# Four row buffers and gathers five tiles ahead in the expert stage of a layer with attention and experts

**Profile.** One profiled execution on the slowest core, in us unless ns is written; L12 is line 12 of the kernel. 1 busy time (PEld: TensorE's weight loads), 2 busy tenths in 40 slices (PEclk: granted clock), 3 DMA queues, 4 the chain that ended last, 5 costly groups with the idle time before them and its releaser, 6 DMA issues. The chain is left out here.

```text
span 2016.9 us, 34853 instructions
## 1 busy us (share of the span) xinstructions
PE 1911.5 (95%) x11900; PEld 1595.1 (79%) x11901; DVE 890.3 (44%) x1586; ACT 534.6 (27%) x899; POOL 512.6 (25%) x613
## 2 busy tenths in 40 slices
PE   7999998999999978999999999999989999999997
PEld 5777776777777756888888888888879888989996
DVE  5775767676676674652121212222132333323321
ACT  3232222322222233311111111111132333323332
POOL 2341322314040400016530000000004444444443
PEclk9999999999999998999999999999999999999999
DMA  5021111121121233211020101011035555444443
GB/s 161 27 70 60 62 55 55 54 67 61 57 65 54 70 119 116 89 63 40 25 65 1 62 0 62 0 63 65 33 132 106 117 109 116 88 102 78 77 77 58
DMA packets 70854, 140.26 MB, mean 70 GB/s; under 512 B 16258, under 2 KB 17154, under 8 KB 70626
## 3 DMA queue, kind: packets, MB, share of 16 engines
q1 hardware_dynamic: 52770, 101.47, 15.0%
q0 software_dynamic: 17984, 37.38, 10.7%
HBM read 86.05 MB, written 52.83 MB: 69 GB/s over the span
## 5 line engine op out<-in xcount | busy, mean ns | idle before, releaser
L947 PE MATMUL pt<-xb_hi,s_hi 128*128 128x512 f32 x704 | 275.2, 391 | 6.9 <-DVE s_lo L1106 6.9
L948 PE MATMUL pt<-xb_lo,s_hi 128*128 128x512 f32 x704 | 274.9, 390 | 0.0
L949 PE MATMUL pt<-xb_hi,s_lo 128*128 128x512 f32 x704 | 274.7, 390 | 0.0
L1122 DVE TENSOR_TENSOR hidden<-hidden,pt 128x512 f32<-128x512 f32 x88 | 60.5, 688 | 451.0 <-ACT hidden L893 450.9
L1335 PE MATMUL pu<-e_hi,xgT_hi 128*128 (+1 forms) x568 | 192.7, 339 | 3.1 <-DVE xgT_lo L1415 3.1
L893 ACT ACTIVATE hidden<-pt 128x512 f32<-128x512 f32 x88 | 52.6, 598 | 509.9 <-PE pt L949 509.9
L1337 PE MATMUL pu<-e_hi,xgT_lo 128*128 (+1 forms) x568 | 186.6, 329 | 0.0
L1336 PE MATMUL pu<-e_lo,xgT_hi 128*128 (+1 forms) x568 | 185.6, 327 | 0.0
L947 PEld LDWEIGHTS pt<-xb_hi,s_hi 128*128 128x128 f32 x704 | 132.8, 189 | 34.6 <-issue 7.0
L1430 DVE TENSOR_TENSOR e_hT_lo<-pu,e_hT_hi 128x384 fp32r<-128x384 f32 x71 | 39.5, 557 | 263.9 <-ACT e_hT_hi L1312 263.9
L949 PEld LDWEIGHTS pt<-xb_hi,s_lo 128*128 128x128 f32 x704 | 132.7, 188 | 27.7
(11 more groups left out here) (226 smaller groups left out, 3995.6 us busy)
## 6 DMA issues: line engine op xcount, KB each, us to landing
e_raw<-in_expert_w SPq DMA_DIRECT2D x14, 704.0 KB, 4.8
big<-in_shared_w SPq DMA_DIRECT2D x11, 768.0 KB, 4.4
x<-in_x SPq DMA_DIRECT2D x32, 256.0 KB, 3.0
x_rows<-x SPq DMA_DIRECT2D x32, 256.0 KB, 2.1
xf_rows<-xf SPq DMA_DIRECT2D x32, 256.0 KB, 2.0
xf_T<-xfT SPq DMA_DIRECT2D x32, 256.0 KB, 2.0
rows<-xf_T SPq DMA_DIRECT2D x32, 256.0 KB, 4.2
x1s<-x_rows SPq DMA_DIRECT2D x32, 256.0 KB, 5.1
```

Source lines behind the costliest of these rows:

```text
L947: pe.matmul(out, lh, rh, start=first, stop=False)
L948: pe.matmul(out, lh, rl, start=False, stop=False)
L949: return pe.matmul(out, ll, rh, start=False, stop=last)
L1122: v.tensor_tensor(hid[j][:], hid[j][:], F2[j][:], ALU.mult).then_inc(s_h, 1)
```

**Starting point.**

| what | value |
|---|---|
| time, median of 3 runs (lowest to highest) | 2016.89 us (2016.29 to 2018.3) |
| span of the profiled execution | 2016.9 us |
| TensorE busy, whole span | 1911.5 us (95%) |
| TensorE busy from 1540 to 1560 us | 20.00 of 20 us, granted clock 1.00 |
| TensorE busy from 1560 to 1580 us | 16.79 of 20 us, granted clock 1.00 |
| TensorE busy from 1580 to 1600 us | 19.74 of 20 us, granted clock 0.91 |
| gathers of the expert loop (L1261) | 69, 997 ns of GpSimd each |
| scatters (L1274) | 71, 1600 ns of GpSimd each, 4.9 us to landing |

**Task.**

```python
# n = 4096, c = 512, E = 8, TOPK = 2, F_MOE = 352
router = xf @ gate_w.T
probs = softmax(router, axis=1)
top_p, top_i = top_k(probs, TOPK)
combine = zeros((n, E)).at[arange(n)[:, None], top_i].set(top_p)
h1 = einsum('nc,efc->enf', xf, expert_fc1)
h2 = einsum('nc,efc->enf', xf, expert_fc2)
h = silu(h1) * h2
out_e = einsum('enf,ecf->enc', h, expert_proj)
y = einsum('ne,enc->nc', combine, out_e)
...
y = y + sigmoid(xf @ shared_gate_w.T) * shared
```

**Change tried.** The expert stage uses all four row buffers that were already allocated, with four index columns and four gather semaphores. The shared stage issues the first four gathers instead of two, and GpSimd's body for tile t issues the gather of tile t+5. The loop body has four tiles, with four tiles unrolled ahead of the loop and seven behind it (before: four and three). All other buffers stay at two and are picked by `r % 2`; the rest of the diff is that renaming.

```diff
-PAIRS = (TILES + 1) // 2
+XGS = 4
+QUADS = TILES // XGS
...
-                for i in range(2):
+                for i in range(XGS):
                     nc.gpsimd.tensor_copy(keep["gix"][i][:], keep["table"][:, i, 0:1]).then_inc(keep["s_gix"], 1)
...
-        xg = keep["rows"][0:2]
+        xg = keep["rows"]
...
-        def at(ii, p, per=1, c=0):
-
-            return ii * (2 * per) + (per * p + c)
+        def at(k, r, per=1, c=0):
+
+            return k * (XGS * per) + (per * r + c)
...
-            for ii in (0, 1):
-                body(ii, 0)
-                body(ii, 1)
-            with eng.Fori(2, PAIRS - 2) as ii:
-                body(ii, 0)
-                body(ii, 1)
-            for t in range(2 * (PAIRS - 2), TILES):
-                body(t // 2, t % 2)
-
-        def after(ii, p, n):
-
-            ii, p = ii + (p + n) // 2, (p + n) % 2
-            return None if isinstance(ii, int) and 2 * ii + p >= TILES else (ii, p)
-
-        def is_first(ii, p):
-            return isinstance(ii, int) and ii == 0 and p == 0
+            for r in range(XGS):
+                body(0, r)
+            with eng.Fori(1, QUADS - 1) as k:
+                for r in range(XGS):
+                    body(k, r)
+            for t in range(XGS * (QUADS - 1), TILES):
+                body(t // XGS, t % XGS)
+
+        def after(k, r, n):
+
+            k, r = k + (r + n) // XGS, (r + n) % XGS
+            return None if isinstance(k, int) and XGS * k + r >= TILES else (k, r)
...
-                def gather(ii, p):
-                    positive(pool, s_tx, at(ii, p, 1, -1))
-                    positive(pool, s_g[p], ii * 16)
-                    nc.gpsimd.tensor_copy(gix[p][:], toks[:, bass.ds(at(ii, p, 2), 1)]).then_inc(s_gix, 1)
-                    pool.wait_ge(s_gix, at(ii, p, 1, 1))
+                def gather(k, r):
+                    positive(pool, s_tx, at(k, r, 1, 1 - XGS))
+                    positive(pool, s_g[r], k * 16)
+                    nc.gpsimd.tensor_copy(gix[r][:], toks[:, bass.ds(at(k, r, 2), 1)]).then_inc(s_gix, 1)
+                    pool.wait_ge(s_gix, at(k, r, 1, 1))
                     pool.sem_inc(s_issue, 1)
-                    nc.gpsimd.indirect_dma_start(out=xg[p][:], out_offset=None, in_=a["xf"],
-                                                 in_offset=bass.IndirectOffsetOnAxis(ap=gix[p][:], axis=0))\
-                      .then_inc(s_g[p], 16)
-
-                def body(ii, p):
-                    if (nxt := after(ii, p, 3)) is not None:
+                    nc.gpsimd.indirect_dma_start(out=xg[r][:], out_offset=None, in_=a["xf"],
+                                                 in_offset=bass.IndirectOffsetOnAxis(ap=gix[r][:], axis=0))\
+                      .then_inc(s_g[r], 16)
+
+                def body(k, r):
+                    if (nxt := after(k, r, XGS + 1)) is not None:
                         gather(*nxt)
 
-                    positive(pool, s_add, at(ii, p, 16))
-                    nc.gpsimd.tensor_copy(six[p][:], toks[:, bass.ds(at(ii, p, 2), 1)]).then_inc(s_six, 1)
-                    pool.wait_ge(s_six, at(ii, p, 1, 1))
-                    pool.wait_ge(s_yo, at(ii, p, 1, 1))
+                    positive(pool, s_add, at(k, r, 16))
+                    nc.gpsimd.tensor_copy(six[r % 2][:], toks[:, bass.ds(at(k, r, 2), 1)]).then_inc(s_six, 1)
+                    pool.wait_ge(s_six, at(k, r, 1, 1))
+                    pool.wait_ge(s_yo, at(k, r, 1, 1))
                     pool.sem_inc(s_issue, 1)
-                    nc.gpsimd.indirect_dma_start(out=a["out"], out_offset=bass.IndirectOffsetOnAxis(ap=six[p][:], axis=0),
-                                                 in_=y[p][:], in_offset=None, compute_op=ALU.add).then_inc(s_add, 16)
+                    nc.gpsimd.indirect_dma_start(out=a["out"], out_offset=bass.IndirectOffsetOnAxis(ap=six[r % 2][:], axis=0),
+                                                 in_=y[r % 2][:], in_offset=None, compute_op=ALU.add).then_inc(s_add, 16)
...
-                def turn_x(ii, p):
-                    pe.wait_ge(s_g[p], ii * 16 + 16)
-                    positive(pe, s_xlo, at(ii, p))
+                def turn_x(k, r):
+                    pe.wait_ge(s_g[r], k * 16 + 16)
+                    positive(pe, s_xlo, at(k, r))
                     for c in range(KD):
-                        mm = pe.transpose(TX[:, c * P:(c + 1) * P], xg[p][:, c * P:(c + 1) * P], ident[:])
+                        mm = pe.transpose(TX[:, c * P:(c + 1) * P], xg[r][:, c * P:(c + 1) * P], ident[:])
                     mm.then_inc(s_tx, 1)
...
-                "s_gix": sem("gather_index"), "s_g": [sem(f"gathered{i}") for i in range(2)]}
+                "s_gix": sem("gather_index"), "s_g": [sem(f"gathered{i}") for i in range(XGS)]}
...
-        keep["gix"] = [sb(f"gix{i}", [P, 1], I32) for i in range(2)]
+        keep["gix"] = [sb(f"gix{i}", [P, 1], I32) for i in range(XGS)]
```

More of the change, by code:

```diff
@@ L1207, in tiles, with is_first, refill @@
         def tiles(eng, body):
-            for ii in (0, 1):
-                body(ii, 0)
-                body(ii, 1)
-            with eng.Fori(2, PAIRS - 2) as ii:
-                body(ii, 0)
-                body(ii, 1)
-            for t in range(2 * (PAIRS - 2), TILES):
-                body(t // 2, t % 2)
-        def after(ii, p, n):
-            ii, p = ii + (p + n) // 2, (p + n) % 2
-            return None if isinstance(ii, int) and 2 * ii + p >= TILES else (ii, p)
-        def is_first(ii, p):
-            return isinstance(ii, int) and ii == 0 and p == 0
+            for r in range(XGS):
[8 more added lines that the diff above has]
+            return None if isinstance(k, int) and XGS * k + r >= TILES else (k, r)
+        def is_first(k, r):
+            return isinstance(k, int) and k == 0 and r == 0
         def part(place, i):
             return bass.ds(place * EW + PARTS[i][0], PARTS[i][1] - PARTS[i][0])
-        def refill(eng, ii, p, split):
-            if after(ii, p, 1) is None:
+        def refill(eng, k, r, split):
+            if after(k, r, 1) is None:
                 return
-            e = eng.value_load(keep["fresh"][0:1, bass.ds(at(ii, p), 1)], min_val=0, max_val=E)
+            e = eng.value_load(keep["fresh"][0:1, bass.ds(at(k, r), 1)], min_val=0, max_val=E)
             with eng.If(e < E):
@@ L1295, in split_w @@
                         act.activation(w_hi[:, w], raw[:, wr], ACT.Copy).then_inc(s_whi[i], 1)
[L1297 to L1305, removed]
@@ L1307, in body, with split_x, gate @@
-                def body(ii, p):
-                    if (nxt := after(ii, p, 1)) is not None:
+                def split_x(k, r):
+                    act.wait_ge(s_tx, at(k, r, 1, 1))
+                    positive(act, s_f2, at(k, r, 1, -1))
+                    act.activation(xT_hi[r % 2][:].rearrange("p c t -> p (c t)"), TX[:], ACT.Copy).then_inc(s_xhi, 1)
+                def gate(k, r):
+                    act.wait_ge(s_f1, at(k, r, 1, 1))
+                    positive(act, s_h, at(k, r, 1, -1))
+                    act.activation(silu[r % 2][:], H1[r % 2][:, 0:FE], ACT.Silu).then_inc(s_silu, 1)
@@ L1309, in body @@
+                def body(k, r):
+                    if (nxt := after(k, r, 1)) is not None:
                         gate(*nxt)
[L1310 to L1313, removed]
+                    act.wait_ge(s_th, at(k, r, 1, 1))
+                    positive(act, s_pj, at(k, r, 1, -1))
+                    act.activation(hT_hi[r % 2][:].rearrange("p c t -> p (c t)"), TH[:, 0:KE * P], ACT.Copy).then_inc(s_hhi, 1)
+                    if (nxt := after(k, r, 2)) is not None:
@@ L1314, in body @@
                         split_x(*nxt)
-                    if is_first(ii, p):
+                    if is_first(k, r):
                         split_w(1, [1, 2])
[L1317 to L1320, removed]
+                    refill(act, k, r, split_w)
+                    act.wait_ge(s_pj, at(k, r, 1, 1))
@@ L1322, in _ @@
+                    positive(act, s_add, at(k, r, 16, -16))
+                    act.activation(y[r % 2][:], Y[r % 2][:], ACT.Copy).then_inc(s_yo, 1)
                 first_w(0)
@@ L1344, in turn_x, with expert, fc @@
                     mm.then_inc(s_tx, 1)
-                def expert(ii, p):
-                    e = pe.value_load(keep["expert"][0:1, bass.ds(at(ii, p), 1)], min_val=0, max_val=E - 1)
+                def expert(k, r):
+                    e = pe.value_load(keep["expert"][0:1, bass.ds(at(k, r), 1)], min_val=0, max_val=E - 1)
                     return e, e % RING
-                def fc(ii, p, e, place, f, bank, done):
+                def fc(k, r, e, place, f, bank, done):
                     pe.wait_ge(s_wlo[f], e + 1)
@@ L1353, in fc, with turn_h @@
                     for c in range(KD):
-                        mm = three(bank[:, 0:FE], xT_hi[p][:, c, :], xT_lo[p][:, c, :],
```

(57 more changed lines are left out.)

**Predicted.** TensorE was taken to set the expert stage's pace, broken by late gathers. Four changes at 5.65 - 0.90 us give 19.0 us, the fifth wait about 1 us: 2016.9 - 20 = 1997 us, range 1992 to 2006 us.

**After the run.** The kernel now needs 0.86% less time.

| what | before | after |
|---|---|---|
| median (lowest to highest), 4 runs each | 2017.56 us (2016.29 to 2018.3) | 2000.31 us (1996.4 to 2004.18) |
| after over before, 95% interval | | 0.9914 [0.9896, 0.9931] |
| span of the profiled execution | 2016.9 us | 1997.5 us (its time: 1999.3 us) |
| expert stage, from the first turning to the end of the span | 1495.5 to 2016.9, 521.4 us | 1496.9 to 1997.5, 500.6 us |

The kernel is faster by 17.25 us by the medians; the interval stands for 14 to 21 us. In the two profiles the expert stage alone is 20.8 us shorter, and it starts 1.4 us later.

The account below looks back on a forecast made before the run.

Parts of the forecast that it names:

- TensorE sets the pace at 6.71 us a tile and breaks at changes of expert: Expert stage: an undisturbed tile takes 6.71 us on TensorE; waits for gathers at expert changes break this, 11.9 us in five.
- The gather is late for two reasons, a scatter that goes out late and the reload: At expert changes, ScalarE's weight splitting delays scatter and next gather; that gather meets the raw-weight reload, taking 7.48 us, usually 3.6.
- Two tiles more of lead, about 13 us, cover the delay several times over: Expert stage: each gather issued two tiles, some 13 us, earlier covers a delay of about 4 us, so TensorE's waits go.
- The price: four changes at 4.75 us and about 1 us near the start, 20 us in all: Expert stage: four changes give back 4 x (5.65 - 0.90) = 19.0 us, the wait near the start about 1 us.
- The granted clock is part of the price: After a wait matmuls also run slower for a while; three tiles took 25.78 us instead of 20.13, 5.65 more.
- Some may come back through the scatters: At expert changes, late scatters lose the pause in which they caught up and could hold back ScalarE's copy; no size given.
- The rival: 2 us for code at each pass of the longer loop: Four-tile loop: TensorE waits about 2 us for code at 15 passes, adding 30 us, about 2027 us; slower's chance 0.05.

**Why the prediction was right.**

The main cause is the lead of the gathers against a gather that the weight reload slows down from 3.6 us to between 6.7 and 7.5. With three tiles of lead TensorE waited for it four times, at changes of expert, 2.2 to 3.0 us each, and once near the stage's start, 0.9 us; with the change it waits for none, and the expert stage took 500.6 us instead of 521.4.

- *TensorE sets the pace at 6.71 us a tile and breaks at changes of expert.* Right. The quiet pace is the same in both traces, so the changed loop didn't touch it.
- *The gather is late for two reasons, a scatter that goes out late and the reload.* Both are there, but they don't weigh the same. The prediction named them side by side; the lateness is 1.1 us, the slower landing 3.9 us. With the reload cut to an eighth and the lateness of 1.1 us left in place, the kernel before took 2001.04 us, a ratio of 0.9909 [0.9882, 0.9936], the same gain as the change itself, and the gather at the first change landed in 3.7 us. What the slow landing would cost without the lateness was not tried; of the 3.0 us of wait at that change, 3.0 - 1.1 leaves some 1.9 us, an estimate. That the DMA engines are what the two share fits the Trainium skill, "DMA: Bandwidth & Descriptors", section "Queues, rings and completion order": each DMA engine takes turns between the queues that have work for it, packet by packet. The trace agrees as far as it goes: the gathers ran on queue q0 and the reload on q1 (with the small reload the bytes of q1 in the whole run fell from 101.47 to 91.72 MB, those of q0 stayed at 37.38), and the longest scatter in the stage landed in 5.2 us with the small reload and in 8.6 us with the full one. No run tells apart turns taken in the DMA engines from a limit of the memory behind them.
- *Two tiles more of lead, about 13 us, cover the delay several times over.* Right, and more than needed: with one tile more the stage took 500.9 us and no wait for a gather was left.
- *The price: four changes at 4.75 us and about 1 us near the start, 20 us in all.* In the two chains the three tiles at each of the four changes took 25.78, 25.64, 26.88 and 24.99 us before and 20.81, 20.76, 21.01 and 21.03 us after; that is 19.7 us instead of the 19.0 forecast. That the first change stood for all four was in part luck: they gained 4.97, 4.88, 5.87 and 3.96 us. Near the start, the four tiles from the third turning to the seventh gained 1.2 us (28.36 us before, 27.15 after). The sum of 20.9 is, within 0.1 us, the stage's 20.8.
- *The granted clock is part of the price.* The forecast took it in by counting the tile after the wait. In the kernel before it was 0.66 from 1580 to 1585 us, after a wait of 3 us, a mean of the two levels 2.4 and 1.2 GHz, and that tile took 8.49 us; in the kernel after it is 1.00 in all stretches looked at from 1520 to 1950 us. The Trainium skill, "TensorE: Matmul & The Clock Gate", section "Part 1: The HAM clock gate", has the clock held low by default and released by activity; the trace agrees in the direction, a fall after idle time, but not every such wait brought one (see the last section).
- *Some may come back through the scatters.* They did become tighter (ScalarE waited 17.2 us for their landing instead of 6.9), but TensorE never waited for it.
- *The rival: 2 us for code at each pass of the longer loop.* It didn't happen. No row stood behind the 2 us; in the changed kernel, TensorE's waits in the stage for which the profile shows no cause came to 4.3 us, against 3.9 before, and those for its own sequencer to 3.3 us, against 3.4. With the four-tile body and the old lead the kernel took 2022.17 us beside 2020.34 for the kernel before, ratio 1.0005 [0.999, 1.002].

The median of 2000.31 us is 3 us above the forecast of 1997, and the medians differ by 17.25 us and not by 20. Between the two profiled executions the spans differ by 19.4 us: the stage gave back 20.8 and began 1.4 us later. The profiled execution after, of 1999.3 us, lies 1.0 us below its median; that of before, estimated at 2018.7 us from its span and the 1.8 us by which the time of a run exceeds its span, 1.1 us above. That leaves 17.3 us, the difference of the medians. Such shifts lie within the spread of the runs: the kernel before took 2015.86 to 2027.58 us in 13 runs, and in five profiles of five kernels the expert stage began anywhere from 1495.5 to 1500.9 us, with the code ahead of it unchanged up to the early gathers.

**What to carry to other kernels.**

Where one engine has work for 95% of the time, look for the places where a regular pace breaks, and price the whole disturbed stretch against quiet tiles, not only the wait: here waits of 2.2 to 3.0 us cost 4 to 6 us each. A lead is long enough when it holds the slowest transfer, the one that runs beside a bulk load, not the median one, and also the lateness of its issue; here one tile more was enough, so size it from the maximum landing time and the longest gap between issues. If there is no room for another buffer, moving the bulk load out of the way may serve the same end (not tried): with the reload nearly gone, the short lead caused no wait.

**What the runs showed of the hardware.**

A wait of the same length didn't always cost the clock. At the first change of expert TensorE stood still for about 3.0 us in the kernel before, and the tile after it took 8.49 us; in the kernel with the old lead and the new loop it stood still for about 3.2 us and the tile after it took 6.90 us, while at that kernel's three later changes the tile took 9.63, 8.49 and 8.31 us. The stretches of 5 us with the end of that wait (busy us and instructions of PE, PEld, DVE, ACT, POOL; granted clock; DMA share; GB/s), first of the kernel before:

```profile
1575.00:1580.00 5.00, 2.27 (x15) 2.01 (x14) 0.56 (x1) 1.41 (x3) 0.64 (x2) 1.00 0.87 299
1580.00:1585.00 5.00, 4.74 (x20) 4.51 (x21) 1.33 (x3) 0.60 (x1) 2.52 (x4) 0.66 0.59 98
```

and of the kernel with the old lead:

```profile
1580.00:1585.00 5.00, 2.54 (x17) 2.24 (x15) 0.56 (x1) 1.44 (x3) 0.18 (x1) 1.00 0.86 292
1585.00:1590.00 5.00, 4.30 (x25) 3.95 (x26) 1.33 (x3) 0.60 (x1) 2.80 (x3) 1.00 0.48 68
```

In the first the granted clock falls to 0.66, in the second it stays at 1.00. Where the clock stayed up, the disturbed stretch cost little more than the wait: four tiles, from 1561.73 to 1592.60 us, took 30.87 us, which is 3.1 us over four quiet ones (6.71 us each) and the 0.90 us of a change without a wait. What decides between the two was not tried.
